# Transposes first in the sync queue, the fourth block's LayerNorm moved, the residual added per block, and its reloads and stores issued by GpSimd

## The edit

SyncE keeps the loads for LayerNorm and the transposes; one load (`4n+3`) moves behind the transposes. GpSimd issues the residual's reloads and all stores, between its 1/std operations and the weight loads. Block 3 of a tile prepared two ahead gets its statistics at the end of one position and is normalized at the start of the next, instead of both in the middle of the output phase. The residual is added with one 1024-wide instruction for each block instead of two of 512. In position 0 the weights `w_fr` and `w_fv` are loaded whole and the groups run in plain order; the mixing for position 1 comes behind all eight tanh. In attention half of the affine step goes to ScalarE, the first block's output is added before or right behind it, and the mixing for position 16 is spread anew.

```diff
     def sync_program(sy):
...
             if n < NPOS:
                 for b in range(4):
                     transpose_block(sy, n, b)
+                if prepared_at(n) < p:
+                    load_xp(sy, 4 * n + 3)
             if m < NPOS and prepared_at(m) == p:
                 for b in range(3):
                     load_xp(sy, 4 * m + b)
-            for b in range(4):
-                q = 4 * p + b
-                if is_attn(p):
-                    banks.evacuated(sy, ("AV", p, 2 * b + 1))
-                else:
-                    last = max(tuple(half_order(p)).index(2 * b + h) for h in range(2))
-                    sy.wait_ge(vy.sem, 8 * ffn_no(p) + last + 1)
-                sy.dma_start(out=target(p)[rows(p, b), :], in_=xr[q % NXR][:]).then_inc(d_st[q % NXR], 16)
-                if q + NXR < 4 * NPOS:
-                    load_xr(sy, q + NXR)
-                if b == 1 and m < NPOS and prepared_at(m) == p:
-                    load_xp(sy, 4 * m + 3)
...
+    def store_y(g, q):
+        p, b = divmod(q, 4)
+        if is_attn(p):
+            banks.evacuated(g, ("AV", p, 2 * b + 1))
+        else:
+            g.wait_ge(vy.sem, 4 * ffn_no(p) + b + 1)
+        g.dma_start(out=target(p)[rows(p, b), :], in_=xr[q % NXR][:]).then_inc(d_st[q % NXR], 16)
...
     def gpsimd_program(g):
...
-        for h in range(2):
-            load_w_columns(g, "w_fr", wf1["r"], h, d_fr[h])
-        for h in range(2):
-            load_w_columns(g, "w_fv", wf1["v"], h, d_fv[h])
+        load_w(g, "w_fr", wf1["r"], d_w["w_fr"])
+        load_w(g, "w_fv", wf1["v"], d_w["w_fv"])
         g.dma_start(out=brep[:], in_=BVR).then_inc(d_brep, 16)
-        for p in range(NPOS - 1):
-            pool_rstd(g, p + 1)
...
+        for p in range(NPOS):
+            n, m = p + 1, p + 2
+            if n < NPOS:
+                pool_rstd(g, n, 0 if prepared_at(n) == p else 3, 4)
+            if p:
+                for b in range(3):
+                    load_xr(g, 4 * p + b)
+            if m < NPOS and prepared_at(m) == p:
+                pool_rstd(g, m, 0, 3)
+            for i in {0: (0,), 1: (1,), 2: (2,), 3: (3, 4), 4: (5,), 5: (6,), 6: (7,)}.get(p, ()):
+                load_w_half(g, ("w_g", "w_k", "w_q", "w_v")[i // 2], i % 2)
...
+            for b in range(4):
+                store_y(g, 4 * p + b)
+                if b == 1:
+                    load_xr(g, 4 * p + 3)
...
     def act_ffn(s, p):
...
-            if mixes and 2 <= i < 6:
-                act_mix(s, n, 2 * (i - 2))
-                act_mix(s, n, 2 * (i - 2) + 1)
+            if mixes and prepared_at(n) < p and 2 <= g < 6:
+                act_mix(s, n, 2 * (g - 2))
+                act_mix(s, n, 2 * (g - 2) + 1)
         if mixes:
-            for i in range(8, 16):
+            for i in range(8 if prepared_at(n) < p else 0, 16):
                 act_mix(s, n, i)
+        elif n < NPOS:
+            act_affine(s, n)          # four of the eight affine columns
...
     def v_ffn(v, p):
...
         if later:
-            for b in range(3):
-                v_stats(v, m, b)
+            v_stats(v, m, 0)
+        if n < NPOS and prepared_at(n) < p:
+            v_normalize(v, n, 3)
+        if later:
+            v_stats(v, m, 1)
+            v_stats(v, m, 2)
...
-            if h == 0:
-                v.wait_ge(d_xr[q % NXR], 16 * (q // NXR + 1))
-            y = xr[q % NXR][:, h * 512:(h + 1) * 512]
-            op = v.tensor_tensor(out=y, in0=prod[:, i % 2, :], in1=y, op=ALU.add)
+            banks.evacuated(v, ("V", p, 2 * b + 1))
+            xr_loaded(v, q)
+            op = v.tensor_tensor(out=xr[q % NXR][:], in0=prod.rearrange("p s t -> p (s t)"),
+                                 in1=xr[q % NXR][:], op=ALU.add)
             vy.done(v, op)
-            if i == 3 and later:
-                v_stats(v, m, 3)
-                v_normalize(v, m, 3)
+        if later:
+            v_stats(v, m, 3)
...
     def v_attn(v, p):
...
         if ti == 0:
             v_den(v, p)
+            v_av(v, p, 0)
             v_affine(v, n)            # the other four columns
         elif is_attn(n):
             v_affine(v, n)
             v_den(v, p)
+            v_av(v, p, 0)
```

More of the change, by code:

```diff
@@ L34, in ffn_no @@
     return p if p < NT else p - NT
-def half_order(p):
-    return (0, 2, 4, 1, 3, 5, 6, 7) if p == 0 else range(8)
 def prepared_at(m):
@@ L160, in build_program @@
     d_cols, d_idb, d_cm, d_brep = S("d_cols"), S("d_idb"), S("d_cm"), S("d_brep")
-    d_w = {n: S("d_" + n) for n in ("w_g", "w_k", "w_q", "w_v")}
-    d_fr = [S(f"d_w_fr{h}") for h in range(2)]
-    d_fv = [S(f"d_w_fv{h}") for h in range(2)]
+    d_w = {n: S("d_" + n) for n in ("w_fr", "w_fv", "w_g", "w_k", "w_q", "w_v")}
     d_w0 = [S(f"d_w_fk{i}") for i in range(4)]
@@ L167, in build_program @@
     d_xr = [S(f"d_xr{i}") for i in range(NXR)]
+    d_x0 = [S(f"d_x0_{i}") for i in range(NXR)]
     d_st = [S(f"d_st{i}") for i in range(NXR)]
-    d_xT, v_xa = S("d_xT"), S("v_xa")
+    d_xT, v_xa, act_xa = S("d_xT"), S("v_xa"), S("act_xa")
     v_const, g_const = S("v_const"), S("g_const")
@@ L180, in x_block, with xr_loaded @@
         if n == 0 and b < NXR:
-            return xr[b], d_xr[b], 16
+            return xr[b], d_x0[b], 16
         q = 4 * n + b - NXR
         return xp[q % NXP], d_xp[q % NXP], 16 * (q // NXP + 1)
+    def xr_loaded(e, q):
+        if q < NXR:
+            e.wait_ge(d_x0[q], 16)
+        else:
+            e.wait_ge(d_xr[q % NXR], 16 * (q // NXR))
     def rows(p, b):
@@ L235, in pe_ffn @@
         f = ffn_no(p)
-        w = wf1 if p < NT else wf2
+        w, dw = (wf1, d_w) if p < NT else (wf2, d_w2)
         if p == 0:
@@ L244, in pe_ffn @@
                 pe_wx(t, ("K", p, jc), w["k"], jc, xkT)
-        if p == NT * 2:
-            t.wait_ge(d_w2["w_fr"], 16)
+        if f % NT == 0:
+            t.wait_ge(dw["w_fr"], 16)
         t.wait_ge(v_mix, 16 * f + 16)
-        for g in half_order(p):
-            if p == 0 and g < 2:
-                t.wait_ge(d_fr[g], 16)
+        for g in range(8):
             pe_xw(t, ("R", p, g), w["r"], g, xrT)
-        if p == NT * 2:
-            t.wait_ge(d_w2["w_fv"], 16)
+        if f % NT == 0:
+            t.wait_ge(dw["w_fv"], 16)
         t.wait_ge(act_ka, 8 * f + 8)
-        for g in half_order(p):
-            if p == 0 and g < 2:
-                t.wait_ge(d_fv[g], 16)
+        for g in range(8):
             pe_xw(t, ("V", p, g), w["v"], g, kaT)
@@ L267, in pe_attn @@
             t.wait_ge(d_w["w_k"], 32)
-        t.wait_ge(v_xa, 8 * a + 8)
+        t.wait_ge(v_xa, 4 * a + 4)
+        t.wait_ge(act_xa, 4 * a + 4)
         for jc in range(8):
@@ L333, in load_xp, with load_xr, load_first @@
         sy.dma_start(out=xp[q % NXP][:], in_=source(n)[rows(n, b), :]).then_inc(d_xp[q % NXP], 16)
-    def load_xr(sy, q):
+    def load_xr(e, q):
         p, b = divmod(q, 4)
-        if q >= NXR:
-            sy.wait_ge(d_st[q % NXR], 16 * (q // NXR))
-        sy.dma_start(out=xr[q % NXR][:], in_=source(p)[rows(p, b), :]).then_inc(d_xr[q % NXR], 16)
+        e.wait_ge(d_st[q % NXR], 16 * (q // NXR))
+        e.dma_start(out=xr[q % NXR][:], in_=source(p)[rows(p, b), :]).then_inc(d_xr[q % NXR], 16)
+    def load_first(sy, b):
+        sy.dma_start(out=xr[b][:], in_=X[rows(0, b), :]).then_inc(d_x0[b], 16)
     def transpose_block(sy, n, b):
@@ L351, in sync_program @@
         sy.dma_start(out=cols[:], in_=COLS).then_inc(d_cols, 16)
-        load_xr(sy, 0)
+        load_first(sy, 0)
         sy.dma_start(out=idb[:], in_=IDB).then_inc(d_idb, 16)
-        load_xr(sy, 1)
-        load_xr(sy, 2)
+        load_first(sy, 1)
+        load_first(sy, 2)
         load_xp(sy, 0)
@@ L373, in sync_program @@
                     load_xp(sy, 4 * m + b)
-            for b in range(4):
-                q = 4 * p + b
-                if is_attn(p):
-                    banks.evacuated(sy, ("AV", p, 2 * b + 1))
-                else:
-                    last = max(tuple(half_order(p)).index(2 * b + h) for h in range(2))
-                    sy.wait_ge(vy.sem, 8 * ffn_no(p) + last + 1)
-                sy.dma_start(out=target(p)[rows(p, b), :], in_=xr[q % NXR][:]).then_inc(d_st[q % NXR], 16)
-                if q + NXR < 4 * NPOS:
-                    load_xr(sy, q + NXR)
-                if b == 1 and m < NPOS and prepared_at(m) == p:
-                    load_xp(sy, 4 * m + 3)
-        for s in range(NXR):
-            sy.wait_ge(d_st[s], 16 * len(range(s, 4 * NPOS, NXR)))
     def pool_rstd(g, n, first=0, end=4):
@@ L417, in gpsimd_program @@
         pool_rstd(g, 0, 0, 1)
-        g.wait_ge(d_xr[1], 16)
+        g.wait_ge(d_x0[1], 16)
         for i in range(4):
@@ L438, in gpsimd_program @@
                     load_w(g, name, wf2[name[3:]], d_w2[name])
+            for b in range(4):
+                store_y(g, 4 * p + b)
+                if b == 1:
+                    load_xr(g, 4 * p + 3)
+        for s in range(NXR):
```

(63 more changed lines are left out.)

## The computation

```python
# x: (16, 2048, 1024) float32
def ffn(x):                       # x_prev: x shifted by one token, zeros first
    xr, xk = mu_r*x + (1-mu_r)*x_prev, mu_k*x + (1-mu_k)*x_prev
    return sigmoid(xr @ W_r.T) * (relu(xk @ W_k.T)**2 @ W_v.T)
def attn(x):                      # x already normalized
    xn = layernorm(x) * g + b
    q, k, v = split(xn @ qkv_w + qkv_b)
    k = elu(k * sigmoid(xn @ gate_w + gate_b)) + 1
    q = elu(q) + 1
    A = tril(q @ k.T)             # no softmax
    return (A @ v) / (sum(q * cumsum(k)) + 1e-6)
x = x + 0.5 * ffn(layernorm(x))
x = x + attn(layernorm(x))
x = x + 0.5 * ffn(layernorm(x))
```

## Baseline

| | |
|---|---|
| median of three runs | 1531.87 us |
| profiled execution, its time | 1524.4 us |
| its span (slowest core; the others from 1501.0) | 1522.8 us |
| TensorE busy | 1383.7 us (91%) |
| VectorE busy | 860.1 us (56%) |
| ScalarE busy | 567.6 us (37%) |
| GpSimd busy | 113.1 us (7%) |
| DMA, mean | 129 GB/s |

### One profiled run, no edit

The page is one execution under the profiler, slowest core; times in us unless marked ns, Lnnn a source line. Parts: engine busy times, 40 slices in busy tenths (PEclk is TensorE's granted clock), DMA queues, the critical chain, the costliest instruction groups (busy, mean ns, idle before and its releaser), DMA issues.

```text
span 1522.8 us, 20800 instructions; the slowest of 8 cores (1501.0 to 1522.8 us)
## 1 busy us (share of the span) xinstructions
PE 1383.7 (91%) x6479; PEld 626.5 (41%) x6608; DVE 860.1 (56%) x1502; ACT 567.6 (37%) x948; POOL 113.1 (7%) x217
## 2 busy tenths in 40 slices
PE   4638889888989999999999999999998899999998
PEld 2213334333434444444444444444443344444443
DVE  5334755575537765654714766563705766677653
ACT  3223535363542241321312232221415355455462
POOL 2101000110000100010100101010100100000000
PEclk9869899999999999999999999999999999999999
DMA  8986556755673333233222333333294555664443
GB/s 156 179 89 175 158 152 153 205 155 157 163 190 111 93 102 105 90 84 111 62 53 80 83 111 84 111 83 111 54 181 137 158 163 141 192 190 157 125 120 130
DMA packets 145195, 196.23 MB, mean 129 GB/s; under 512 B 102464, under 2 KB 106560, under 8 KB 143680
## 3 DMA queue, kind: packets, MB, share of 16 engines
q1 hardware_dynamic: 138624, 173.66, 40.3%
q0 software_dynamic: 6464, 21.23, 9.2%
HBM read 141.65 MB, written 50.33 MB: 126 GB/s over the span
## 4 chain that ended last, share of the span: by engine, by line
PE 47%; DMA 17%; issue 11%; DVE 10%; SPq 9%; ACT 5%; POOL 1%; DVEq 1%; ACTq 0%; POOLq 0%
PE ps L222 23%; PE ps L230 12%; SPq L347 8%; DMA y1s<-xr 6%; PE ps L302 6%; PE ps L286 6%; DVE xr L635 4%; DMA xT<-xn 3%; ACT RC L459 3%; DMA y<-xr 2%; DVE RB L626 2%; ACT RC L476 2%; DMA xp<-x 2%; DVE bst L541 1%; DMA y2s<-xr 1%
## 5 line engine op out<-in xcount | busy, mean ns | idle before, releaser
L222 PE MATMUL ps<-xT,RA 128*128 128x512 bf16 x1505 | 331.7, 379 | 1.6
L459 ACT ACTIVATE RC<-xT,cder 128x512 f32<-128x512 bf16 x256 | 176.2, 718 | 382.8 <-DMA xT<-xn 197.3
L588 DVE SCALAR_TENSOR_TENSOR RC<-xT,cols_s,RC 128x512 bf16<-128x512 bf16 x256 | 185.7, 747 | 231.4 <-ACT RC L459 231.2
L222 PEld LDWEIGHTS ps<-xT,RA 128*128 128x128 bf16 x1536 | 150.5, 98 | 181.9 <-issue 1.3
L230 PE MATMUL ps<-RB 128*128 128x512 bf16 x502 | 118.5, 394 | 44.9 <-ACT RC L476 44.3
L495 ACT ACTIVATE RC<-ps,cder 128x512 f32<-128x512 f32 x64 | 44.0, 687 | 280.7 <-PE ps L222 280.7
L541 DVE BATCH_NORM_STATS2 bst<-xp 128x6 f32<-128x512 f32 x186 | 118.8, 681 | 50.6 <-DMA xp<-x 35.9
L222 PE MATMUL ps<-RC,RB 128*128 128x512 bf16 x440 | 111.1, 407 | 27.9 <-DVE RB L626 27.4
L302 PE MATMUL ps<-RB,RC 128*128 128x512 bf16 x528 | 122.3, 388 | 11.6 <-DVE xr L712 10.6
L222 PE MATMUL ps<-RC,RA 128*128 128x512 bf16 x501 | 118.6, 390 | 14.7 <-DVE RB L626 14.0
L395 POOL TENSOR_SCALAR vare<-mv 128x1 f32<-128x1 f32 x96 | 28.3, 295 | 1309.9 <-DVE mv L543 1309.8
(11 more groups left out here) (61 smaller groups left out, 1185.6 us busy)
## 6 DMA issues: line engine op xcount, KB each, us to landing
xr<-x SPq DMA_DIRECT2D x32, 512.0 KB, 4.3
y1s<-xr SPq DMA_DIRECT2D x32, 512.0 KB, 5.1
xp<-y1s SPq DMA_DIRECT2D x32, 512.0 KB, 3.5
xr<-y1s SPq DMA_DIRECT2D x32, 512.0 KB, 4.1
y2s<-xr SPq DMA_DIRECT2D x32, 512.0 KB, 5.0
xp<-y2s SPq DMA_DIRECT2D x32, 512.0 KB, 5.1
xr<-y2s SPq DMA_DIRECT2D x32, 512.0 KB, 3.9
y<-xr SPq DMA_DIRECT2D x32, 512.0 KB, 4.0
```

The lines of the kernel that those rows point to most:

```text
L222: op = t.matmul(out=ps[:], lhsT=w[:, cc, jc * 128:(jc + 1) * 128], rhs=act[:, cc, :], start=(cc == 0), stop=(cc == 7))
L459: s.activation(out=u32[:, m % 2, :], in_=xT[:, cc, X0 - 1:X0 - 1 + TT], func=AF.Identity, scale=om[:, cc:cc + 1]).then_inc(act_u, 1)
L588: v.scalar_tensor_tensor(out=dst[:, cc, :], in0=xT[:, cc, X0:X0 + TT], scalar=mu[:, cc:cc + 1], in1=u32[:, m % 2, :], op0=ALU.mult, op1=AL ...
```

## Timing with the edit

Change in run time: -3.4%.

The changed kernel takes 1481.58 us against 1532.32 us: ratio 0.966, with an interval of 0.964 to 0.969, so 50.7 us less.

What follows compares the result with a forecast made beforehand. The prediction held the first pass bound not by TensorE but by a once-per-position ring of waits through stores and reloads. Gains of 42, 10, 6 and 6 us made 64, of which it kept 57: 1475 us, range 1448 to 1512.

Steps and rivals of the forecast that it cites:

- The ring of the first pass: First feed-forward pass: a once-per-position chain of store, reload, store, transposes is cut; position 50.1 to about 44 us, 42 us gained.
- The start: Position 0: tanh no longer behind mixing that waits for late transposes, output matmuls move ahead; 10 us, less some for weights.
- Attention: Attention: adding the first block before the affine step, half of that on ScalarE, removes most of 10.6 us waits: 6 us.
- The last pass: Last pass: fewer, wider adds and no LayerNorm between them remove about half of 14.0 us of waits: 6 us.
- 64 us of terms: Whole kernel: 42 us first pass, 10 us start, 6 us attention, 6 us last pass; 57 us of them kept.
- the slower rival: GpSimd delivers late, VectorE frees banks 4 us later in 24 positions, first-pass gain halves: about 1,596 us; slower: 0.05.
- all four terms: Gains forecast for first pass (42 us), start (10 us), attention (6 us) and last pass (6 us).

## Afterwards

### Why the prediction was right on the time, and wrong in several of its steps

The main cause of the 50.7 us is twofold. On core 0, 60 us were gained in two stretches and 13 us lost elsewhere. The larger gain, 36.0 us, is the first feed-forward pass, where a position went from 50.0 to 44.8 us: the new order of the engines' work and the stores' move to GpSimd give most of it only together. The other, 24.1 us, is the start: the feed-forward weights arrive in whole rows, and the first attention weight half is issued later, so that the DMA transposes for position 1 are no longer held up. With only these loads put back as they were, the ratio to the kernel before rises from 0.966 to 0.983, that is 26 us.

The forecast was 1475 us, in a range of 1448 to 1512; measured were 1481.6 us. That the sum came so near is in part luck, as the steps show.

**The ring of the first pass: size nearly right, mechanism half right.** The prediction said that the change cuts the ring of store, reload, store and transposes, and that seven positions give 42 us. They gave 36.0 us, 44.8 us for a position where about 44 were forecast. The step that failed is that transposes would wait for no store any more. The ring isn't cut: the last add of a position still waits for a reload that waits for a store (5.99 and 4.21 us in the chain), and the transposes stand behind that add, since VectorE, in order, comes only then to the last copy from their buffer. And the queue isn't the sole cause. Core 0, us for positions 1 to 7, divided by seven:

| | old order on VectorE, ScalarE | new order |
|---|---|---|
| stores and reloads on SyncE | 50.0 | 48.5 |
| stores and reloads on GpSimd | 50.3 | 44.8 |

The column "new order" includes the fourth block's LayerNorm moved, the wide add and the load behind the transposes; the upper left is the kernel before, the lower right the changed one. The lower left has its weight halves well away from the transposes. Over the eight cores the means are 49.7 and 47.9 in the first row, 49.9 and 44.7 in the second: of the 5.0 us the order alone gives 1.9, the queue alone nothing, and the other 3 come only with both. Which of the three parts of the order does it wasn't tried one by one. With the stores still on SyncE, TensorE's waits for banks that VectorE frees fall from 24.8 to 2.3 us, but its waits for tanh rise from 16.7 to 26.9 us, as four stores in a row hold the transposes for 29 us.

**The start: wrong cause, and too small.** The prediction gave 10 us to tanh instructions that no longer stand behind the next position's mixing, and took a little off for weights that come in one piece. It is the other way round. With the mixing put back between the tanh, the ratio stayed at 0.967: nothing. The transposes end late either way, and TensorE waits 17.6 us at the output matmuls instead of 16.7 us at the next position. What moved the first store from 116.6 to 92.5 us is that the transposes ended earlier: all four were issued in 6.9 us instead of 34.7, and the last landed at 78.7 us instead of 98.4. Issuing only the first attention weight half early again cost about 6 us; the rest came back with `w_fr` and `w_fv` in column halves as well, where the last transpose landed at 103.3 us and the first store left at 117.1. The prediction took the transposes' lateness as given, where it was a cost of the traffic beside them.

**Attention: wrong sign.** Predicted was 6 us gained from adding the first block earlier and sharing the affine step. The waits of 10.6 us for VectorE at the attention output did go. But ScalarE now mixes for position 16 between the copies of position 15, in order, and that mixing waits for transposes. They are issued over 34 us while 6 MB of weights come in; core 0:

```profile
1045.43 34.14 SPq L346 DMA_TRANSPOSE xT<-xn  x4
```

TensorE then waits 18.1 us, and the part from attention's first tanh to the first store of `y` grew by 6.9 us. With the mixing put back behind the copies the ratio was 0.959, some 11 us better than the change as made, and that part took 736.6 us, 5.3 less than before. So the 6 us forecast for the rest of the attention change were about right; the cost of the newly spread mixing was put at nothing.

**The last pass: nothing, where 6 us were forecast.** Positions 17 to 23 take 311.8 us against 311.4. The waits for banks that VectorE frees fell from 14.0 to 3.4 us, more than the half that was forecast, but 10.6 us of waits for tanh came in their place. Transposes that now run beside reloads (median landing 10.0 us against 3.8) aren't the reason: with the stores back on SyncE they land in 3.8 us, and the waits are 2.3 and 14.0 us and the stretch 314.8 us. What holds the tanh there stays open. And the prediction left out the end: from the last store's issue to the end of the span there are 9.3 us when GpSimd issues it and 3.2 when SyncE does, 6.1 us lost. With the stores on SyncE and all else of the change kept it was 4.0 us.

So 64 us of terms were 24.1 + 36.0 - 6.9 - 0.4 - 6.1 = 46.7 us on core 0; by luck an underrated start covered in part for two terms that failed and one that was missing. The price of the slower rival has a slip of its own: it takes off 32 us, half of all four terms, where only the ring's gain was to halve. With 21 + 22 = 43 us it comes to 1,585 us and not 1,596.

### What to carry to other kernels

A transfer that the critical chain waits for has to be looked at together with whatever else flows at that moment: moving a weight load in time, or giving it longer rows, can be worth more than rearranging engines. A queue freed of blocking waits pays only if the engine order behind it can use the time; here moving stores and reloads to GpSimd's queue was a loss of about 2% alone, with the weight loads kept away from the transposes, and a gain of 1.1% on top of the new order. Waits that go from one engine's account can come back on another's, as they did in the last pass; what counts is the time of the stretch. Before an instruction that waits for a DMA is put between others of an in-order engine, ask what else of that engine's work TensorE needs next.

### What the runs showed of the hardware

- DMA transposes suffer far more from traffic beside them than was allowed for. One 128x1024 block lands in 3.9 us (median) in the first pass of the kernel before, in 8 to 12 us where GpSimd's queue has three reloads of 512 KB beside it, and in 17 to 26 us where a weight half, converted to bf16 in the transfer, comes to them. The queue holds up the next one too: four were issued in 6.9 us at the start of the changed kernel, with no weight beside them, and in 34 to 46 us beside weights. The Trainium skill, page "DMA: Bandwidth & Descriptors", section "Queues, rings and completion order", says that each DMA engine goes round the queues that have work and changes only at packet boundaries. That a transpose in one queue slows when another is full agrees with the traces (3.9 against 17.4 us on core 0); no run shows where the engines change queues.
- With `w_fr` and `w_fv` loaded in column halves the software queue took 5024 packets for the 7.60 MB of the first 110 us, with whole rows 1152 packets for the same 7.60 MB. The halves of `w_fv` landed 45.3 and 66.4 us after their issue (before), the whole weight after 38.8 us (changed kernel). Halves meant to arrive earlier arrived later.
- A store issued by GpSimd as the program's last act costs some 6 us: 9.3 us from its issue to the end of the span, against 3.2 us for SyncE in the kernel before and 4.0 us with the new order. The landing itself isn't slower (medians of 3.3 and 4.0 us for the stores of `y`), so the time seems to lie behind it; what it is wasn't looked into.
